# A graph-attention kernel: the second layer's projection is made tile by tile inside the first layer's walk over the edges

## What was changed

Tiles are ranked by rising degree. For each tile a body number `due` is worked out, the first body after its last step, at most one tile per body; the step table (16 bytes per step instead of 8) carries for each body the tile that is due, or a spare 51st tile if none is. Each body of the first walk then makes that tile's ELU on VectorE, turns and multiplies it on TensorE, copies it on ScalarE, and GpSimd scatters its row block into the second table between the second and the third step of the next body. The number of bodies is now `due` of the last tile plus one. The stage `proj2` is gone. Scratch space is laid out more tightly, and the ranking works in smaller pieces to fit it. The core of the diff:

```diff
+        next_ps = bank[5][:, 0:DIM + 8]
+        slot_x, slot_neg, slot_er = vecs[:, 0, :], vecs[:, 1, :], vecs[:, 4, 0:HEADS]
+        slot_xT = vecs[:, 3, :].rearrange("p (k n) -> p k n", k=2)
...
             def walk(L):
                 c = layers[L]
                 g = c["g"]
                 done, n = bodies(pool, L)
-                with pool.Fori(0, n) as k:
+                def gathers(k, first=False):
                     for s in range(STEPS):
+                        if s == 2 and L == "gnn1" and not first:
+                            slot_write(k)
                         if s % 2 == 0:
                             hold(pool, S(f"walk_idx_in{s // 2}"), (done + k) * 32 + 32 * (phase_of[L] + 1))
                         hold(pool, S(f"walk_rows_free{s}"), done + k + (phase_of[L] + 1))
                         for r in range(ROUNDS):
                             gather(c["ring"][s][:, r, :], table[L], idx[s // 2][:, (s % 2) * ROUNDS + r:(s % 2) * ROUNDS + r + 1],
                                    S(f"walk_rows_in{s}"))
+                def slot_write(k):
+                    hold(pool, S("slot_index"), k)
+                    scatter(table["gnn2"], gi[0][:, :], row[0][:, :], S("slot_out"))
+                if L == "gnn1":
+                    gathers(0, first=True)
+                    with pool.Fori(0, n - 1) as k:
+                        gathers(k + 1)
+                    slot_write(n)
+                    hold(pool, S("slot_out"), n * 16 + 16)
+                else:
+                    with pool.Fori(0, n) as k:
+                        gathers(k)
...
             walk("gnn1")
             ordering("ffn")
-            tiles_loop("proj2", None, table["gnn2"], row)
             walk("gnn2")
...
-            walk("gnn1")
-            projection("proj2", exponentials)
+            def next_tile(k):
+                probabilities(k, 0)
+                probabilities(k, 1)
+                hold(act, S("slot_neg"), k + 1)
+                act.activation(slot_neg, slot_neg, ACT.Exp).then_inc(S("slot_exp"), 1)
+                probabilities(k, 2)
+                hold(act, S("slot_turned"), k + 1)
+                act.activation(slot_xT, turned_ps.rearrange("p (k n) -> p k n", k=2), ACT.Copy).then_inc(S("slot_turned_in"), 1)
+                probabilities(k, 3)
+                hold(act, S("slot_next"), k + 1)
+                hold(act, S("slot_out"), k * 16 + 16)
+                w = width(64)
+                act.activation(row[0][:, 0:w].rearrange("p (h d) -> p h d", h=HEADS)[:, :, 0:64], next_ps[:, 0:DIM].rearrange("p (h d) -> p h d", h=HEADS), ACT.Copy)
+                act.activation(row[0][:, w:w + 4], next_ps[:, DIM:DIM + 4], ACT.Copy)
+                act.activation(slot_er, next_ps[:, DIM + 4:DIM + 8], ACT.Copy).then_inc(S("slot_row"), 1)
+            act.sem_inc(S("slot_row"), 1)
+            _, n = bodies(act, "gnn1")
+            with act.Fori(0, n) as k:
+                next_tile(k)
             walk("gnn2")
...
                     m.then_inc(S(g + "_looked"), 1)
@@ -827,12 +871,30 @@
                     for r in range(ROUNDS):
                         m = pe.matmul(bank[s % 2][:, 0:w], ident[:, :], prod[s % 2][:, r, :], start=(r == 0), stop=(r == ROUNDS - 1))
                     m.then_inc(S("walk_summed"), 1)
+                def slot_turn(k):
+                    pe.wait_ge(S("slot_xn"), k + 1)
+                    for h in range(2):
+                        m = pe.transpose(turned_ps[:, h * P:(h + 1) * P], slot_x[:, h * P:(h + 1) * P], ident[:, :])
+                    m.then_inc(S("slot_turned"), 1)
+                def slot_product(k):
+                    pe.wait_ge(S("slot_turned_in"), k + 1)
+                    pe.wait_ge(S("slot_row"), k + 1)
+                    for h in range(2):
+                        m = pe.matmul(next_ps, slot_xT[:, h, :], wpair[:, 1, h, :], start=(h == 0), stop=(h == 1))
+                    m.then_inc(S("slot_next"), 1)
                 if L == "gnn1":
                     hist_edge(True)
                     with pe.Fori(0, HIST_BODIES) as k:
                         for s in range(STEPS):
                             step(k, s)
+                            if s == 1:
+                                slot_turn(k)
+                            if s == 2:
+                                slot_product(k)
                             hist_group("ffn", k * 2 + s // 2, s % 2)
                     hist_edge(False).then_inc(S("list_hist_done"), 1)
                     starts("ffn")
...
             ranks("gnn")
             steps("gnn")
             walk("gnn1")
-            project("proj2", lambda h: wpair[:, 1, h, :], DIM + 8)
             steps("ffn")
             walk("gnn2")
...
@@ -1019,7 +1085,6 @@
                 line(V.tensor_copy(deg, hist_ps))
                 dve.sem_inc(S("list_for_pe"), 1)
                 line(V.tensor_scalar(class_b, deg, float(CLASSES - 1), None, ALU.min))
-                line(V.tensor_scalar(class_b, class_b, -1.0, float(CLASSES - 1), ALU.mult, ALU.add))
                 line(V.tensor_tensor(of_class, iota_b[:, 0:CLASSES].unsqueeze(1).to_broadcast([P, TILES, CLASSES]),
                                      class_b.unsqueeze(2).to_broadcast([P, TILES, CLASSES]), ALU.is_equal))
                 dve.sem_inc(S("list_for_pe"), 1)
...
                 line(V.tensor_copy(facts[:, 2, :], xb[:, 0:TILES]))
-                line(V.tensor_copy(total_i, tb[:, TILES:TILES + 1]))
-                line(V.tensor_scalar(more_i, total_i, 2, None, ALU.logical_shift_right))
-                line(V.tensor_scalar(counts[g][:, 0:1], more_i, 1.0, float(least_bodies[g]), ALU.add, ALU.max))
+                line(V.tensor_scalar(due_i, tb[:, 1:TILES + 1], float(STEPS - 1), None, ALU.add))
+                line(V.tensor_scalar(due_i, due_i, 2, None, ALU.logical_shift_right))
+                now, then = due_now
+                line(V.tensor_tensor(now, due_i, iota_f[:, 0:TILES], ALU.subtract))
+                for j in range(6):
+                    d = 1 << j
+                    line.put(V.tensor_copy(then[:, 0:d], now[:, 0:d]))
+                    line(V.tensor_tensor(then[:, d:TILES], now[:, d:TILES], now[:, 0:TILES - d], ALU.max))
+                    now, then = then, now
+                line(V.tensor_tensor(due, now, iota_f[:, 0:TILES], ALU.add))
+                line(V.tensor_scalar(counts[g][:, 0:1], due[:, TILES - 1:TILES], 1.0, float(least_bodies[g]), ALU.add, ALU.max))
                 line(V.tensor_scalar(counts[g][:, 1:2], xb[:, TILES:TILES + 1], 1.0, None, ALU.max))
                 line(V.tensor_scalar(more_i, counts[g][:, 0:1], 2.0, None, ALU.add))
...
                     mine(V.tensor_scalar(within, unit_f, -1.0, float(DUMMY_UNIT * P * WIDE // ROUNDS), ALU.mult, ALU.add))
                     mine(V.tensor_tensor(within, within, looked[:, :, 3], ALU.mult))
+                    mine(V.tensor_copy(body_i, step_no))
+                    mine(V.tensor_scalar(body_i, body_i, 2, None, ALU.logical_shift_right))
+                    mine(V.tensor_copy(body_f, body_i))
+                    mine(V.tensor_tensor(is_due, due.unsqueeze(1).to_broadcast([P, 4, TILES]), body_f.unsqueeze(2).to_broadcast([P, 4, TILES]), ALU.is_equal))
+                    mine(V.tensor_tensor(is_due, is_due, tile_less.unsqueeze(1).to_broadcast([P, 4, TILES]), ALU.mult))
+                    mine(V.tensor_reduce(project, is_due, X, ALU.add))
                     hold(dve, S(g + "_step_out_free"), k + 1)
-                    mine(V.tensor_copy(step_out[:, :, 0], looked[:, :, 0]))
-                    V.tensor_tensor(step_out[:, :, 1], unit_f, within, ALU.add).then_inc(S(g + "_steps_ready"), 1)
+                    mine(V.tensor_scalar(step_out[:, :, 2], project, float(TILES), None, ALU.add))
+                    mine(V.tensor_tensor(step_out[:, :, 0], looked[:, :, 0], looked[:, :, 3], ALU.add))
+                    V.tensor_tensor(step_out[:, :, 1], unit_f, within, ALU.add).then_inc(S(g + "_window"), 1)
                     mine(V.tensor_scalar(step_no, step_no, float(WINDOW), None, ALU.add))
                     mine(V.tensor_scalar(step_f, step_f, float(WINDOW), None, ALU.add))
...
+                    finished = {}
                     steps = len(bodies_here) * STEPS
+                    def slot(t):
+                        k, s = place_of(t)
+                        q = finished[t // STEPS]
+                        if s == 0:
+                            sv = sums[:, bass.ds(q * w, w)].rearrange("p (h d) -> p h d", h=HEADS)
+                            mine(V.scalar_tensor_tensor(rstd[0][:, :].unsqueeze(2), sv[:, :, 64:65], 0.0, sv[:, :, 64:65], ALU.is_le, ALU.add))
+                            mine(V.reciprocal(rstd[0][:, :], rstd[0][:, :]))
+                            mine(V.tensor_tensor(slot_x.rearrange("p (h d) -> p h d", h=HEADS), sv[:, :, 0:64], rstd[0][:, :].unsqueeze(2).to_broadcast([P, HEADS, 64]), ALU.mult))
```

(70 more changed lines are left out.)

96 lines of the change are left out of this document (51 added, 45 removed).

## The computation

```python
def _gat_layer(h, W, al, ar, b, src, dst, n_nodes, n_heads, d, residual):
    feat = (h @ W).reshape(n_nodes, n_heads, d)          # 256 -> 4 heads x 64
    el = jnp.einsum('nhd,hd->nh', feat, al)
    er = jnp.einsum('nhd,hd->nh', feat, ar)
    e = el[src] + er[dst]
    e = jnp.where(e > 0, e, NEG_SLOPE * e)
    emax = jax.ops.segment_max(e, dst, num_segments=n_nodes)
    ex = jnp.exp(e - emax[dst])
    denom = jax.ops.segment_sum(ex, dst, num_segments=n_nodes)
    alpha = ex / jnp.where(denom[dst] > 0, denom[dst], 1.0)
    rst = jax.ops.segment_sum(alpha[:, :, None] * feat[src], dst, num_segments=n_nodes)
    if residual:
        rst = rst + h.reshape(n_nodes, n_heads, d)
    return jax.nn.elu(rst + b.reshape(1, n_heads, d)).reshape(n_nodes, n_heads * d)
...
h = _gat_layer(inputs, W1, al1, ar1, b1, src, dst, N, H0, HID, residual=False)
h = _gat_layer(h, W2, al2, ar2, b2, src, dst, N, H1, HID, residual=True)
```

## The kernel as it stood

| | |
|---|---|
| time, median of 3 runs | 5470.01 us (5469.8 to 5470.91) |
| the profiled execution: its own time | 5479.89 us |
| the profiled execution: its span | 5477.8 us |
| VectorE busy | 3272.4 us (60%) |
| GpSimd busy | 3197.5 us (58%) |
| TensorE matmul busy | 2618.6 us (48%) |
| ScalarE busy | 758.4 us (14%) |
| mean granted TensorE clock | 0.721 of full speed |

### Its profile

The page is one execution under the profiler, slowest core; times in us unless marked ns, Lnnn a source line. Parts: engine busy times, 40 slices in busy tenths (PEclk is TensorE's granted clock), DMA queues, the critical chain, the costliest instruction groups (busy, mean ns, idle before and its releaser), DMA issues.

```text
span 5477.8 us, 71487 instructions
## 1 busy us (share of the span) xinstructions
PE 2618.6 (48%) x11840; PEld 1926.3 (35%) x11842; DVE 3272.4 (60%) x10955; ACT 758.4 (14%) x2353; POOL 3197.5 (58%) x3253
## 2 busy tenths in 40 slices
PE   4500255555555544555555552000137999999400
PEld 2300144443333322333433331000126777777300
DVE  9998477887655556555555555699253333333354
ACT  1100001000011111000000000000023444444200
POOL 0041677777677643777777774400546777777732
PEclk9755677777778765777777875555558999999755
DMA  2000333333444411444444443100211222222234
GB/s 87 28 3 7 66 99 95 98 99 87 97 108 108 83 29 43 108 108 109 108 108 109 108 109 67 57 8 4 57 34 32 37 35 37 35 37 37 28 96 145
DMA packets 310419, 376.57 MB, mean 69 GB/s; under 512 B 189223, under 2 KB 221864, under 8 KB 310340
## 3 DMA queue, kind: packets, MB, share of 16 engines
q0 software_dynamic: 137568, 297.93, 23.7%
q1 hardware_dynamic: 151168, 44.90, 3.6%
q10 hardware_dynamic: 21604, 32.98, 1.6%
HBM read 319.08 MB, written 56.63 MB: 69 GB/s over the span
## 4 chain that ended last, share of the span: by engine, by line
POOL 39%; issue 30%; DVE 15%; DMA 10%; PE 3%; DVEq 2%; POOLq 1%; SPq 1%; ACT 0%; ACTq 0%
POOL ring L538 36%; DMA ring<-table,idx 3%; DMA result<-prod,gi 2%; POOL region L538 2%; DMA ring<-x,gi_in 1%; DVE region L1089 1%; DVE region L1090 1%; PE bank L861 1%; PE bank L828 1%; DVE region L1082 1%; DMA x<-ring,gi 1%; DVE region L1083 1%; DVE region L989 1%; DVE region L991 1%; DVE prod L1294 1%
## 5 line engine op out<-in xcount | busy, mean ns | idle before, releaser
L538 POOL DMA_INDIRECT ring<-table,idx x2736 | 2670.6, 976 | 917.7 <-issue 821.8
L828 PE MATMUL bank<-prod,ident 128*128 128x260 f32 x3712 | 1314.8, 517 | 1107.6 <-DVE prod L1294 1102.7
L828 PEld LDWEIGHTS bank<-prod,ident 128*128 128x128 f32 x3712 | 916.5, 258 | 1450.4 <-issue 1272.8
L1271 DVE TENSOR_TENSOR zbuf<-ring,er 128x16 f32<-128x16 f32 x684 | 121.7, 178 | 1313.3 <-DMA ring<-table,idx 994.3
L1294 DVE TENSOR_TENSOR prod<-ring,bank 128x1040 f32<-128x1040 f32 x464 | 572.1, 1233 | 5.1
L930 PE MATMUL bank<-region 128*128 128x256 f32 x1600 | 442.8, 425 | 75.9 <-ACT region L714 75.9
L854 PE MATMUL bank<-ident,ring 128*128 128x128 f32 x200 | 49.6, 386 | 800.3 <-DVE ring L1399 706.2
L631 ACT ACTIVATE bank<-escore 128x20 f32<-128x20 f32 x464 | 88.5, 191 | 2410.2 <-DVE escore L1284 2363.9
L930 PEld LDWEIGHTS bank<-region 128*128 128x128 f32 x1600 | 317.0, 208 | 173.9 <-ACT region L714 95.4
L921 PE MATMUL bank<-big,region 128*128 (+1 forms) x3200 | 372.6, 277 | 4.9 <-DVE row_f L1418 4.9
L921 PEld LDWEIGHTS bank<-big,region 128*128 128x128 f32 x3200 | 363.1, 193 | 21.8 <-issue 21.8
(11 more groups left out here) (295 smaller groups left out, 3672.0 us busy)
## 6 DMA issues: line engine op xcount, KB each, us to landing
ring<-table,idx POOLq DMA_INDIRECT x2736
expert_outputs<-region ACTq DMA_DIRECT2D x100, 256.0 KB, 2.5
region<-expert_outputs SPq DMA_DIRECT2D x50, 512.0 KB, 4.3
idx<-gnn_slots SPq DMA_DIRECT2D x472, 2.0 KB
table<-row ACTq DMA_DIRECT2D x50, 132.0 KB
big<-in_x SPq DMA_DIRECT2D x5, 1280.0 KB, 11.6
region<-in_L_ffn_W SPq DMA_DIRECT2D x2, 2048.0 KB, 12.3
place<-gnn_steps SPq DMA_DIRECT2D x240, 0.0 KB
```

Of the source, the lines that this page charges most:

```text
L538: pool.indirect_dma_start(tile, None, tab, bass.IndirectOffsetOnAxis(ap=index.bitcast(U32), axis=0)).then_inc(sem, 16)
L828: m = pe.matmul(bank[s % 2][:, 0:w], ident[:, :], prod[s % 2][:, r, :], start=(r == 0), stop=(r == ROUNDS - 1))
L1271: m = mine.put(V.tensor_tensor(zbuf[:, :, :], rg[s][:, :, w:w + 4], er[:, hc].unsqueeze(1).to_broadcast([P, ROUNDS, HEADS]), ALU.add))
```

## Forecast, written ahead of the run

The prediction took GpSimd, issuing gathers, as the bound around the change. It set 161 us saved between the walks against 161 us added (97 us body growth, extra bodies of 22, 22 and 12, list arithmetic 8): 5472 us, range 5425 to 5530.

## Timing with the edit

Change in run time: +2.8%.

The changed kernel takes 5621.08 us (median of 4 runs, 5617.4 to 5628.74) against 5469.91 us before on the same chip: ratio 1.0279, 95% interval 1.0261 to 1.0296. It is 151 us slower.

The account below looks back on a forecast made before the run.

Parts of the forecast that it names:

- a draw: Whole kernel: costs and savings of 161 us each cancel; within 0.2% of the time before, chance 0.24.
- 61 us were forecast: First walk, part with histograms: 1.9 us more for each of 32 bodies, +61 us in the prediction's sum.
- That GpSimd's gathers bound the walk: First walk: GpSimd issues gathers at 1.25 us each, 20 us per body of sixteen, 22.4 us with histograms.
- That removing the second projection's stage saves 161 us: Between the walks: 266 us shrink to an estimated 105 us, the order's scatters and the step table staying.
- That each list gets one body more, 22, 22 and 12 us: All walks: last projection follows the last step; 22 us in each graph walk, about 12 us in the third.
- That the new VectorE work "just fills" its waits, so a histogram body grows by 1.9 us: First walk's histogram bodies: 3.7 us of new VectorE work fills 3.7 us of row waits; 1.9 us growth each.
- That the scatter costs its issue, 1.25 us: Each first-walk body: one more indirect scatter on GpSimd, priced like a gather at 1.25 us.
- 58 us forecast there: First walk after the histograms: 36 us for 26 bodies' growth and 22 us for one added body.
- That the list arithmetic adds 8 us: Up to the first gather: list arithmetic adds 8 us.
- The way to the slower side: Histogram bodies: in-order ScalarE and TensorE work couples engines, 4 us growth, 5540 us; slower given chance 0.38.

## Looking back

### Why the prediction was wrong

The kernel was forecast a draw at 5472 us, range 5425 to 5530, and took 5621.08 us, 151 us more than before, because the first walk's bodies grew far more than priced, above all the 32 that also make the second list's histogram: 22.4 to 27.9 us each, 175 us in all where 61 us were forecast. The cause, shown by edits, is two things of nearly equal size.

- **The place of the scatter in GpSimd's queue, about 84 us.** GpSimd issues in order. The projected tile's scatter stood between the second and third step's gathers of the next body and waited for VectorE's last operation of the body before, 143 us in 29 waits, and the gathers behind it waited too. With the scatter moved behind the fourth step's gathers and nothing else changed, the kernel went from 2.8% to 1.3% slower than before; moved one step the other way it took 8.3% more than before (a single run).
- **VectorE full in the histogram bodies, about 85 us.** With the scatter moved late, these bodies still took 26.2 us, and GpSimd waited 120 us for VectorE to free ring slots. With most of VectorE's arithmetic for the tile left out as well (so that the layer is no longer computed) they took 23.7 us, and the kernel came to 0.9969 of the time before (1.0126 - 0.9969 = 1.6%). VectorE's share is its new operations, and loads of tile numbers into registers that they brought into the open; how much is due to each was not tried apart.

Point by point:

- *That GpSimd's gathers bound the walk:* right for the kernel before, and for the later bodies; in the histogram bodies after the change VectorE is the bound as soon as the scatter's wait is out of the way.
- *That removing the second projection's stage saves 161 us:* right. The stretch between the walks fell from 266 to 99 us, 167 us; the 50 scatters of the order and the step table stayed, as forecast.
- *That each list gets one body more, 22, 22 and 12 us:* right in kind. The walks have 59, 59 and 56 bodies; the second walk grew by 22 us and the part behind it by 16 us. Three empty bodies added to the kernel before cost 69 us by themselves.
- *That the new VectorE work "just fills" its waits, so a histogram body grows by 1.9 us:* this is the step that failed; the body grew by 5.5 us. All 110 us of VectorE's idle time in front of its scoring were taken as waits for rows, 3.7 us a body. Only 70 us were, 2.3 us in each of 30 bodies; the other 40 were marked "issue", and 37 of them are seven turns of VectorE's loop at 5 to 6 us each, which the new work did not fill: the turns take 5.4 to 5.8 us after the change. The new work was also larger than the 3.7 us forecast. Its operations took 3.1 us a body (93 us in 30 bodies), and the time marked "issue" grew from 40 to 129 us in 30 bodies with the scatter moved late, 3.0 us a body: before the change VectorE's queue loaded the tile numbers while a histogram compare was executing, after it the queue waits for the new operations first and then loads, a fifth number among them, while VectorE stands still. These 6.1 us less the 2.3 us of room are 3.8 us, as much as the body grew with the scatter moved late (22.4 to 26.2).
- *That the scatter costs its issue, 1.25 us:* this failed too. Its issue did cost that, 1.3 us a body with everything else out of the way (23.7 against 22.4). The forecast left out what it waits for and what stands behind it. In the later bodies, where VectorE has room, the same wait cost 32 us: that stretch took 655 us with the scatter between the second and the third step's gathers and 623 us with it behind the fourth's. It is the larger part of the difference between the 58 us forecast there and the 98 us measured.
- *That the list arithmetic adds 8 us:* it did not show; the first gather came 1 us earlier.
- *The way to the slower side* (ScalarE's and TensorE's in-order work couples the engines, and histogram bodies grow by 4 us, 5540 us) had the right kind of mechanism and put it on the wrong engines: with ScalarE's and TensorE's part all in place, the bodies went down to GpSimd's own bound. It was GpSimd's queue and VectorE, together 5.5 us a body.

The sum by the runs: -167 us between the walks; +175 us in 32 histogram bodies, of which 42 are the scatters' issue (23.7 - 22.4 us), 80 VectorE's arithmetic (26.2 - 23.7) and 54 the scatter's place (27.9 - 26.2), in this order (with the arithmetic left out first, it counts 1.8 us a body and the place 2.4); +98 us in the rest of the walk, of which 32 are the scatter's place, 24 one more body (as in the kernel before with one more), 35 by estimate the issue of 27 scatters at 1.3 us, and 7 stay open; +22 and +16 us for the bodies added to the other walks; together 143 us with the 1 us ahead, the difference of the two spans.

### What to carry to other kernels

A DMA that is put among others on an in-order issuing engine costs its issue, its wait, and the run-ahead of all that stands behind it: ask when its data are ready against when the queue reaches it, and put it behind the transfers that the buffers already allow. Before work is moved into an engine's idle time, split that time by what ended it: waits for rows can be filled, time marked "issue" is the engine's own queue at work. And look at what the queue does under cover of a long operation: work with a wait of its own, put in front of register loads, took that cover away here. Where a rounding rule gives a loop one trip more, it is paid in every loop that uses the count, here 69 us for three empty bodies.

### What the runs showed of the hardware

- Reading a number from on-chip memory into a register takes VectorE's queue 0.304 us for the load, and 0.21 us for what follows it (register arithmetic and a bounds test); the same line's three queue instructions in the kernel after:

```profile
L1382 DVEq TENSOR_LOAD <-tid x59: 303/304/309, 617.0 to 2141.2; - x59
L1382 DVEq FUSED_REGOPS  x59: 183/183/183, 617.3 to 2141.5; - x59
L1382 DVEq SEQ_ASSERT  x59: 23/23/23, 617.5 to 2141.7; - x59
```

  From one load to the next pass 0.6 us. Whether VectorE stands still meanwhile depends on what was issued ahead: in the part with histograms some 63 of 72 us of such loads ran under a VectorE operation in the kernel before, and some 10 of 92 us in the kernel after (counted from the two traces at 0.61 us a load).
- A turn of VectorE's loop over four bodies cost 5 to 6 us of idle VectorE in the kernel before, seven times in the part with histograms. 2.9 to 3.9 us of it pass between the branch and the queue's next instruction, and two register loads follow. The profile marks all of it "issue".
- In the kernel before, a gather's issue took 1098 ns on average in the part with histograms and about 946 ns (348.08 us for 368) in the bodies without. The Trainium skill, GPSIMD Engine Reference, section 1 (Specifications), says that GpSimd shares its interfaces to on-chip memory with VectorE and contends with some of VectorE's instructions. These two averages go with it (VectorE's histogram compares run only in the first); no run here separated it from other causes.
- Empty bodies are not cheap: in the kernel before with one more per walk they cost 23 us each on average, while a normal body without histograms takes 20 us. At the end of the first walk VectorE waited 3.4 to 4.4 us for rows at four steps, and GpSimd waited 3.73 and 3.81 us for indices that had not landed. All gathers of an empty body ask for the same row; whether that, the late indices or the walk's end is the reason was not tried.
